# Rotary partners in a linear attention: VectorE's row shuffle in place of two projections, with a new order of the steps

## The diff under test

The two projections with swapped weights, their two SiLUs and the preparation of `wq_rot` and `wk_rot` go away. VectorE instead swaps the halves of each head in the activated q and k by one stream_shuffle each (`c ^ 4` within every 32 rows). GpSimd writes q and k times cosine into tiles of their own, multiplies the shuffled tiles by sine, and now makes the two sums that VectorE made. A sample has six bank uses, not eight. The order changes too. TensorE turns the gated output of the late sample before the projection of Q, not after both. VectorE takes the next sample's input-norm statistics behind the last masks, and its normalisation behind `gate_out`. GpSimd takes the late reciprocal root first, and places the values before the input norm's reciprocal root.

```diff
--- before.py
+++ after.py
@@ -419,11 +419,10 @@
         wq, wk, wv, wo, wg1, wg2, lnw, lnb = w.wq, w.wk, w.wv, w.wo, w.wg1, w.wg2, w.lnw, w.lnb
         cos, sin, causal, own_head, head_of_four = w.cos, w.sin, w.causal, w.own_head, w.head_of_four
         minus_half, v_heads, w_in, x_in, W_IN = w.minus_half, w.v_heads, w.w_in, w.x_in, w.W_IN
-        wq_rot, wk_rot = m.sb("wq_rot", [P, D]), m.sb("wk_rot", [P, D])
         wg1T, wg = m.sb("wg1T", [8, P]), m.sb("wg", [P, D])
 
         xn, hT = w.xn, m.sb("hT", [P, N])
-        act = {n: m.sb("act_" + n, [P, N]) for n in ("q", "q_rot", "k", "k_rot")}
+        act = {n: m.sb("act_" + n, [P, N]) for n in ("q", "q_rot", "q_cos", "k", "k_rot", "k_cos")}
         qr = [m.sb(f"qr{p}", [P, N]) for p in (0, 1)]
         kr = [m.sb(f"kr{p}", [P, N]) for p in (0, 1)]
         q_heads = m.sb("q_heads", [P, 2, J0, N])
@@ -445,6 +444,7 @@
         turned, hT_done, k_tok_done = S("turned"), S("hT_done"), S("k_tok_done")
         filled, emptied = [S("filled0"), S("filled1")], [S("emptied0"), S("emptied1")]
         cos_done, sin_done, rot_done, q_heads_done = S("cos_done"), S("sin_done"), S("rot_done"), S("q_heads_done")
+        swapped = S("swapped")
         v_heads_done = S("v_heads_done")
         energy_done, masked_done, av_done, gated_done = S("energy_done"), S("masked_done"), S("av_done"), S("gated_done")
         o_turned, stats2_done, moments2_done, ve2_done, rstd2_done, shift2_done = (
@@ -453,8 +453,8 @@
             S("on_done"), S("on_turned"), S("oT_done"), S("wo_g_done"), S("y_done"), S("x_done"))
 
 
-        USES = 4
-        Q, Q_ROT, K, K_ROT, V, GATE, KT, SUMS = range(2 * USES)
+        USES = 3
+        Q, K, V, GATE, KT, SUMS = range(2 * USES)
 
         fold = Fold(m, k, raw.w, raw, ps_p, emptied, B * USES)
 
@@ -475,12 +475,22 @@
             def _(eng):
                 eng.wait_ge(w_in, W_IN)
 
-                def turn_by_position(s, i):
+                def by_cosine(s, i):
                     name = "qk"[i]
-                    eng.wait_ge(emptied[0], nth(2 * i, s))
-                    eng.tensor_tensor(act[name][:, :], act[name][:, :], cos[:, :], ALU.mult).then_inc(cos_done, 1)
-                    eng.wait_ge(emptied[1], nth(2 * i + 1, s))
+                    eng.wait_ge(emptied[i], nth((Q, K)[i], s))
+                    eng.tensor_tensor(act[name + "_cos"][:, :], act[name][:, :], cos[:, :], ALU.mult).then_inc(cos_done, 1)
+
+                def by_sine(s, p, i, before):
+                    name = "qk"[i]
+                    eng.wait_ge(swapped, 2 * s + i + 1)
                     eng.tensor_tensor(act[name + "_rot"][:, :], act[name + "_rot"][:, :], sin[:, :], ALU.mult).then_inc(sin_done, 1)
+                    rot = (qr, kr)[i][p]
+                    eng.wait_ge(cos_done, 2 * s + i + 1)
+                    eng.wait_ge(sin_done, 2 * s + i + 1)
+                    if before is not None:
+                        eng.wait_ge(energy_done, before * 16 + 16)
+                        eng.wait_ge(av_done, before * T + T)
+                    eng.tensor_tensor(rot[:, :], act[name + "_cos"][:, :], act[name + "_rot"][:, :], ALU.add).then_inc(rot_done, 1)
 
                 def place_values(s, p):
                     eng.wait_ge(emptied[0], nth(V, s))
@@ -504,23 +514,26 @@
                 def step(s, front, late, ahead, p):
                     if late is not None:
                         gate_output(late)
-                    if front is not None:
-                        turn_by_position(front, 0)
                     if late is not None:
                         late_rstd(late)
                     if front is not None:
-                        turn_by_position(front, 1)
+                        by_cosine(front, 0)
+                        by_cosine(front, 1)
+                        by_sine(front, 1 - p, 0, late)
+                        by_sine(front, 1 - p, 1, late)
+                    if front is not None:
+                        place_values(front, 1 - p)
                     if ahead is not None:
                         w.norm_rstd(eng, k, ahead)
-                    if front is not None:
-                        place_values(front, 1 - p)
 
                 def late(s):
                     gate_output(s)
                     late_rstd(s)
 
-                turn_by_position(0, 0)
-                turn_by_position(0, 1)
+                by_cosine(0, 0)
+                by_sine(0, 0, 0, None)
+                by_cosine(0, 1)
+                by_sine(0, 0, 1, None)
                 place_values(0, 0)
                 raw.pool_setup(eng)
                 w.norm_rstd(eng, k, 1)
@@ -545,7 +558,7 @@
                         for t in range(T):
                             last = eng.matmul(ps_p[0][:, t * P:(t + 1) * P], hT[:, t * P:(t + 1) * P], wv[:, :], start=True, stop=True)
                     else:
-                        last = eng.matmul(ps_p[n % 2][:, :], {Q: wq, Q_ROT: wq_rot, K: wk, K_ROT: wk_rot, GATE: wg}[n][:, :], hT[:, :],
+                        last = eng.matmul(ps_p[n % 2][:, :], {Q: wq, K: wk, GATE: wg}[n][:, :], hT[:, :],
                                           start=True, stop=True)
                     last.then_inc(filled[n % 2], 1)
 
@@ -626,16 +639,14 @@
                     if front is not None:
                         turn(front, late)
                     carried(s, p)
+                    if late is not None:
+                        turn_gated(late, front)
                     if front is not None:
                         project(front, Q)
-                        project(front, Q_ROT)
-                    if late is not None:
-                        turn_gated(late, front)
                     energy(s, p, 1)
                     values(s, p, 0)
                     if front is not None:
                         project(front, K)
-                        project(front, K_ROT)
                     else:
                         fold.tensor_turn_queries(eng)
                         fold.tensor_turn_keys(eng)
@@ -672,15 +683,12 @@
                 warm(eng, k, ps_o, 0, 1)
                 eng.wait_ge(w_in, W_IN)
                 project(0, Q)
-                eng.wait_ge(w_ready, 1)
-                project(0, Q_ROT)
                 eng.transpose(ps_e[0][0:8, 0:P], wg1[:, :], k.ident[:, :]).then_inc(wg_t, 1)
                 project(0, K)
-                project(0, K_ROT)
                 eng.wait_ge(wg_c, 1)
                 eng.matmul(ps_e[1][:, 0:D], wg1T[:, :], wg2[:, :], start=True, stop=True).then_inc(wg_m, 1)
                 project(0, V)
-                eng.wait_ge(w_ready, 2)
+                eng.wait_ge(w_ready, 1)
                 project(0, GATE)
                 turn_k(0, 0)
                 sums(0, 0)
@@ -697,7 +705,7 @@
                 def bend(s, n):
                     eng.wait_ge(filled[n % 2], nth(n, s))
                     eng.wait_ge(rot_done, 2 * s)
-                    eng.activation(act[("q", "q_rot", "k", "k_rot")[n]][:, :], ps_p[n % 2][:, :], ACT.Silu).then_inc(emptied[n % 2], 1)
+                    eng.activation(act["qk"[n]][:, :], ps_p[n % 2][:, :], ACT.Silu).then_inc(emptied[n % 2], 1)
 
                 def part_heads(s, p, before):
 
@@ -739,9 +747,7 @@
                     if front is not None:
                         modulate(front)
                         bend(front, Q)
-                        bend(front, Q_ROT)
                         bend(front, K)
-                        bend(front, K_ROT)
                     else:
                         fold.scalar_queries(eng)
                     if late is not None:
@@ -763,13 +769,10 @@
 
                 modulate(0)
                 bend(0, Q)
-                bend(0, Q_ROT)
                 eng.wait_ge(wg_t, 1)
                 eng.activation(wg1T[:, :], ps_e[0][0:8, 0:P], ACT.Copy).then_inc(wg_c, 1)
                 bend(0, K)
-                bend(0, K_ROT)
                 eng.wait_ge(wg_m, 1)
-                eng.wait_ge(w_ready, 1)
                 eng.activation(wg[:, :], ps_e[1][:, 0:D], ACT.Copy).then_inc(w_ready, 1)
                 keep_values(0, 0)
                 keep_gate(0, 0)
@@ -781,22 +784,16 @@
             def _(eng):
 
                 eng.wait_ge(w_in, W_IN)
-                for src, rot in ((wq, wq_rot), (wk, wk_rot)):
-                    for half in (0, 1):
-                        of = lambda t, h: t[:, :].rearrange("p (n h r) -> p n h r", h=2, r=4)[:, :, h, :]
-                        last = eng.tensor_copy(of(rot, half), of(src, 1 - half))
-                last.then_inc(w_ready, 1)
 
                 def normalise(s):
                     eng.wait_ge(turned, s)
                     w.normalise(eng, k, s)
 
-                def rotate(s, p, i):
+                def swap_halves(s, i):
                     name = "qk"[i]
-                    eng.wait_ge(cos_done, 2 * s + i + 1)
-                    eng.wait_ge(sin_done, 2 * s + i + 1)
-                    rot = (qr, kr)[i][p]
```

(31 more changed lines are left out.)

## What the kernel has to compute

```python
def _layernorm(x, axis=-1, eps=1e-05):
    m = jnp.mean(x, axis=axis, keepdims=True)
    v = jnp.var(x, axis=axis, keepdims=True)
    return (x - m) / jnp.sqrt(v + eps)
...
    def _L0_attn_ref(x, Wq, Wk, Wv, Wo, Wg1, Wg2, ln_w, ln_b):
...
        B, N, EMBED, HEADS = (1, 256, 128, 16)
        HD = EMBED // HEADS
...
        def _rope(t):
            d = t.shape[-1]
            n = t.shape[-2]
            inv_freq = 1.0 / BASE ** (jnp.arange(0, d, 2, dtype=jnp.float32) / d)
            pos = jnp.arange(n, dtype=jnp.float32)
            ang = pos[:, None] * inv_freq[None, :]
            cos = jnp.concatenate([jnp.cos(ang), jnp.cos(ang)], axis=-1)
            sin = jnp.concatenate([jnp.sin(ang), jnp.sin(ang)], axis=-1)
            t1, t2 = (t[..., :d // 2], t[..., d // 2:])
            rot = jnp.concatenate([-t2, t1], axis=-1)
            return t * cos + rot * sin
        b, n, _ = x.shape
        q = jax.nn.silu(x @ Wq)
        k = jax.nn.silu(x @ Wk)
        v = x @ Wv
        split = lambda t: t.reshape(b, n, HEADS, HD).transpose(0, 2, 1, 3)
        q, k, v = (split(q), split(k), split(v))
        q = _rope(q)
        k = _rope(k)
        energy = jnp.einsum('bhnd,bhmd->bhnm', q, k)
        mask = jnp.tril(jnp.ones((n, n), dtype=energy.dtype))
        energy = energy * mask
        out = jnp.einsum('bhnm,bhmd->bhnd', energy, v)
        out = out.transpose(0, 2, 1, 3).reshape(b, n, EMBED)
        gate = jax.nn.sigmoid(x @ Wg1 @ Wg2)
        out = out * gate
        mu = out.mean(axis=-1, keepdims=True)
        var = ((out - mu) ** 2).mean(axis=-1, keepdims=True)
        out = (out - mu) / jnp.sqrt(var + EPS) * ln_w + ln_b
        return out @ Wo
```

## The kernel as it stood

| | before |
|---|---|
| median of 3 runs | 846.53 us (842.62 to 848.53) |
| the profiled execution | 848.71 us, its span 846.5 us |
| TensorE busy (matmul) | 761.2 us, 90% of the span |
| VectorE busy | 603.6 us, 71% |
| GpSimd busy | 437.2 us, 52% |
| ScalarE busy | 434.8 us, 51% |
| stretch from 80 to 100 us: TensorE, VectorE, ScalarE, GpSimd | 18.79, 16.76, 9.08, 9.29 us busy of 20 |
| granted TensorE clock there | 1.00 |

### Its profile

How to read it: one execution, slowest core, us unless ns; L and a number is a source line. 1 busy time by engine, 2 the same in 40 slices (tenths; PEclk the granted TensorE clock), 3 DMA queues, 4 the chain that set the end, 5 groups by cost and what they waited for, 6 DMA issues and landing times. The chain is left out here.

```text
span 846.5 us, 14831 instructions
## 1 busy us (share of the span) xinstructions
PE 761.2 (90%) x4902; PEld 496.2 (59%) x4902; DVE 603.6 (71%) x1377; ACT 434.8 (51%) x783; POOL 437.2 (52%) x450
## 2 busy tenths in 40 slices
PE   5889999986998997979999999999999999897886
PEld 3445555564897777945654555555655546343676
DVE  2687888775777745848677777788777776866773
ACT  1344444422445853313665657575856656563663
POOL 3645444301442933540484849486666858553353
PEclk9999999997999997998999999999999999998999
DMA  6310000002000000000000000000000000000012
GB/s 209 92 42 2 0 0 2 1 2 56 2 1 17 1 0 14 2 28 1 2 1 2 1 2 1 2 0 1 0 0 1 1 2 1 2 0 1 6 33 63
DMA packets 18661, 12.53 MB, mean 15 GB/s; under 512 B 4434, under 2 KB 17473, under 8 KB 18474
## 3 DMA queue, kind: packets, MB, share of 16 engines
q1 hardware_dynamic: 18218, 11.65, 4.6%
q0 software_dynamic: 384, 0.13, 0.1%
HBM read 9.53 MB, written 2.11 MB: 14 GB/s over the span
## 5 line engine op out<-in xcount | busy, mean ns | idle before, releaser
L1977 DVE TENSOR_REDUCE a_top<-a_ps_m 128x1 f32<-128x512 f32 x240 | 156.3, 664 | 58.2 <-PE a_ps_m L1733 57.7
L1895 ACT ACTIVATE a_expo<-a_ps_s 128x512 f32<-128x512 f32 x256 | 149.6, 603 | 71.7 <-PE a_ps_s L1743 67.0
L1683 POOL TENSOR_TENSOR a_expo_sum<-a_expo_sum,a_expo 128x512 f32<-128x512 f32 x106 | 139.9, 1320 | 15.4 <-ACT a_expo L1895 5.1
L1742 PE MATMUL a_ps_s<-a_q_both,a_key_hi 128*128 128x512 f32 x256 | 111.2, 435 | 1.9 <-ACT a_expo L1895 0.8
L1683 POOL TENSOR_TENSOR a_expo_sum<-a_expo 128x512 f32<-128x512 f32 x53 | 68.4, 1291 | 75.4 <-ACT a_expo L1895 75.4
L1733 PE MATMUL a_ps_m<-a_key_hi,a_q_hi 128*128 128x512 f32 x240 | 99.4, 414 | 7.9 <-DVE a_top L1977 5.0
L1743 PE MATMUL a_ps_s<-a_q_hi,a_key_lo 128*128 128x512 f32 x256 | 101.9, 398 | 0.0
L812 DVE TENSOR_TENSOR masked<-ps_e,causal 128x512 f32<-128x512 f32 x128 | 79.1, 679 | 11.7 <-PE ps_e L576 11.7
L1742 PEld LDWEIGHTS a_ps_s<-a_q_both,a_key_hi 128*128 128x128 f32 x256 | 48.5, 189 | 55.7 <-ACT a_expo L1895 41.0
L1946 DVE RECIPROCAL a_inverse<-a_total 128x64 f32<-128x64 f32 x128 | 66.7, 533 | 11.4 <-ACT a_total L1884 11.4
L1733 PEld LDWEIGHTS a_ps_m<-a_key_hi,a_q_hi 128*128 128x128 f32 x240 | 45.8, 191 | 32.9 <-DVE a_top L1977 13.7
(11 more groups left out here) (359 smaller groups left out, 1627.5 us busy)
## 6 DMA issues: line engine op xcount, KB each, us to landing
x<-in_L_attn_x_dram SPq DMA_DIRECT2D x8, 256.0 KB, 2.8
gates<-gate_scratch SPq DMA_DIRECT2D x1, 2048.0 KB, 7.1
out_dram<-x SPq DMA_DIRECT2D x8, 256.0 KB, 2.3
wmod<-in_L_wmod_dram SPq DMA_DIRECT2D x2, 384.0 KB, 4.1
f_wo<-in_L_attn_W_O_dram SPq DMA_DIRECT2D x1, 512.0 KB
z_w<-in_L_ffn_w_dram SPq DMA_DIRECT2D x2, 256.0 KB
cos<-in_cos_dram SPq DMA_DIRECT2D x1, 256.0 KB
sin<-in_sin_dram SPq DMA_DIRECT2D x1, 256.0 KB
```

Of the source, the lines that this page charges most:

```text
L1683: eng.tensor_tensor(expo_sum[:, h % RING, :], expo[:, h % RING, 0, :] if t == 1 else expo_sum[:, h % RING, :], expo[:, h % RING, t, :], AL ...
L1742: eng.matmul(ps_s[n % 2][:, :], key_hi[:, p, t * P:(t + 1) * P], q_both[:, p, h, :], start=True, stop=False)
L1895: eng.activation(expo[:, h % RING, t, :], ps_s[n % 2][:, :], ACT.Exp, scale=SCALE).then_inc(expo_done, 1)
L1977: eng.tensor_reduce(top[:, n:n + 1], rough_bank(n, back is None)[:, :], AX.X, ALU.max).then_inc(top_done, 1)
```

## On the chip

Change in run time: -1.1%.

The changed kernel takes 837.26 us (median of 4 runs, 834.31 to 839.58) against 846.74 us (median of 4 runs, 842.62 to 848.53). The ratio is 0.9887, with a 95% interval of 0.9857 to 0.9918, a gain of 1.1%. The profiled execution took 839.58 us, its span 837.7 us.

A forecast was written before the change was run, and what follows sets the result against it. TensorE was taken to bound the linear attention's step almost alone, VectorE second. Seven steps gaining 7 us, 1.4 us lost at the first sample and up to 1 us gained last made about 6 of 846.5: 840.5 us, range 835 to 847.

The forecast's parts named there:

- TensorE bounds the step almost alone: Linear attention's steady steps: TensorE goes from task to task nearly without a gap, in a step of 20.54 us.
- the second bound: VectorE in the linear attention's step: waits 1.69 us for the turned gated output; the change takes two sums from it.
- this 1.69 us gap: VectorE's wait per step for TensorE's turn of the gated output, behind both Q projections; most of it was to close.
- The loop that was to set the step: Chain through all engines from turn to turn in each linear attention step: about 19.5 us, a gain of 1.0 us.
- three GpSimd operations: In the step's loop after K and SiLU: cosine k, sine q and sum q, one after another, 1.27 us each.
- 1.0 us for each of seven steps: Gain of the linear attention's steps by the loop through all engines: 7 us over seven steps.
- the normalisation behind the gate: End of the step's loop: normalisation of 1.10 us, before done a whole mask group earlier, now stands behind the gate.
- six GpSimd operations in a row: First sample's rotation, running alone: six of 1.27 us from 19.16 end at 26.8, not 25.35, a loss of 1.4 us.
- The feared collision: Strongest opposing case: shuffle and GpSimd delay each other, 1.1 us on the loop each step; time about 850 us.
- The last step: Last step of the linear attention: was to gain up to 1 us.

## Looking back

### Why the prediction was right, and which of its terms were off

**Direction and range.** The forecast was 840.5 us (835 to 847) from 846.53; measured were 837.26 us, 1.1% less, ratio 0.9887 (0.9857 to 0.9918). It gave a gain over 1% a chance of 0.28 and one under 1% a chance of 0.61, so the less likely outcome came. Only 6.52 us of the 9.5 us between the medians (0.8%) are traced to the change, close to the 6 us that the forecast added up. The rest is not, so that the gain passed 1% is not shown to be the change's doing.

**Main cause, shown.** The linear attention's step is shorter because TensorE no longer computes two projections in it. TensorE's busy time in a step fell from 19.32 to 17.55 us and the step from 20.54 to 19.32. With both projections' work put back on TensorE and nothing else touched, the step was 20.86 us and the kernel 850.86 us, 1.0043 of the original (1.0016 to 1.007). The forecast said that TensorE bounds the step almost alone; that was right. It called VectorE the second bound; that was not: with two sums put back on VectorE, its busy time rose from 16.20 to 17.71 us a step and the step stayed at 19.33 us.

**VectorE's wait for the turned gated output.** The forecast said that most of this 1.69 us gap closes. It closed, but a closed gap is not a gain. In the original kernel the same reordering alone gave 0.9988 (0.9958 to 1.0018) and 0.07 us a step, since VectorE then stood 1.34 us in front of the next mask group, whose energies were still behind both Q projections, and TensorE's wait for oT (the late sample's normalised output) grew from 0.33 to 1.28 us. With the projections gone, putting the turn back behind the Q projection cost 0.31 us a step; that kernel took 841.44 us, of which 1.36 us against 837.26 are located in the steps. The order pays only once the work ahead of it is gone: 0.07 us alone, 0.31 us of the 1.22 together.

**The loop that was to set the step.** The forecast followed K, SiLU, three GpSimd operations, q_heads, the output projection and the gate, and got 19.5 us. The length was close (19.32), but one link was wrong: GpSimd's three operations do not hold q_heads. The q sum ended at 101.74 us and ScalarE's gate conversion, which stands ahead of q_heads in its queue, at 102.14 us. The q_heads copies follow the gate projection, not GpSimd. With the two sums back on VectorE the step stayed at 19.33 us, though GpSimd had one operation less in front of q_heads. The three operations took 4.12 us (97.62 to 101.74 us), not the forecast's 3.81, and still ended ahead of the gate conversion, so the 0.2 us by which the loop came out too long lie elsewhere in it; which term holds them is open. Forecast were 1.0 us for each of seven steps; the first gained 1.58 us, the next five 5.90 us together (1.22 each in the steady part), the seventh 1.00 us, in sum 8.48 us where 7 were forecast. The first step's 1.58 us make up for part of its late start (see the first sample).

**Why not all of TensorE's time came back.** Of 1.77 us, 1.21 reached the step; TensorE's idle time took the rest. The forecast named the normalisation behind the gate. It is one of two chains. The other goes through ScalarE, where oT waits behind the four copies into q_heads (2.55 us). With oT written ahead of q_heads, TensorE's wait of 1.28 us for oT vanished, and the step fell by 0.07 us only, since xn then waited for GpSimd's root of the variance. With the input statistics also moved back between mask groups 1 and 2 it fell to 18.83 us, 0.49 us less. What the statistics alone would bring, and what would remain without the delay of mask group 2, was not separated.

**The first sample.** Forecast: 1.4 us lost, six GpSimd operations in a row. Measured: the first turn of the pipelined steps came 1.96 us later. With the sums back on VectorE it came at 31.18 us, 2.08 us earlier than in the changed kernel and level with the original's 31.30. The mechanism was right. The row of GpSimd operations began at 20.00 us, not at 19.16, since the Q projection in front of it took 1.91 us and not 1.14; the trace's records of the clock explain that (see the last section), and the forecast had no term for it. Nor had it one for what the first step makes up: it was 1.58 us shorter than the original's (18.55 against 20.13 us), so at the second turn the changed kernel was only 0.38 us behind the original, and the sums on GpSimd had cost 1.17 us net.

**The shuffle.** The two were put at 0.6 to 0.8 us each; they took 0.73 and 0.77 us. The feared collision did not come: a shuffle from 97.97 us lasted 0.77 us in the midst of a GpSimd multiply from 97.62 to 98.90 us, and the multiply kept the 1.28 us that the other multiplies of that step took. The add that it replaces in VectorE's queue had lasted 1.79 us beside such a multiply. The Trainium skill, GPSIMD Engine Reference, section on the specifications, says that GpSimd shares its SBUF interfaces with VectorE and that the contention is with VectorE instructions in a two-port mode or with two SBUF inputs; by that rule the one-input shuffle is free of it, and the trace agrees. The Trainium skill, VectorE: DVE Perf Modes, "The perf-mode tier table", has the shuffle at the plain rate only, the same as an fp32 tensor_tensor; the trace agrees, 0.73 us beside 0.69 us for the add on the same tile.

**The end and the rest.** The last step was to gain up to 1 us. Of the 1.65 us gained from the seventh turn to the next stage, 1.00 belong to the seventh step. Behind the turn of `f_uq`, the weights that are prepared there for a later stage, that stretch took 24.75 us at a granted clock of 0.89 in the original and 24.10 us at 0.80 in the changed kernel, and 22.70 to 26.47 us in eight profiles, so no gain of the last step is shown. The original with only the turn moved took the same 25.18 us from the seventh turn to that place as the original, and then 26.47 us at 0.82. Up to that place the change gained 6.52 us where 6 were forecast: 8.48 in seven steps, not 7; 1.96 lost at the start, not 1.4; nothing shown in the last step, not up to 1. The other 3.0 us between the medians are not traced to the change. Code that it doesn't touch took 638.3 to 642.6 us in the eight profiles, and runs of one and the same kernel differ with the granted clock: the original took 842.66 us at a whole-kernel clock of 0.978 and 848.62 us at 0.970.

### What to carry to other kernels

Count an engine's removed work as gain only up to the point where the next chain ends: here 1.77 us less on TensorE gave 1.21 us, and TensorE's wait for oT grew from 0.33 to 1.28 us. A wait on a second engine that ends with the bounding engine's queue is not a gain by itself; closing it gave 0.07 us alone and 0.31 us after the bounding work was gone. Work moved to a slower idle engine can be free in the steady steps and still cost in the first one, where it runs alone (2.08 us at its end here, 1.17 us one step later). A gain is best read where both kernels had the same granted clock: 6.52 us of 9.5 here.

### What the runs showed of the hardware that was not expected

In these traces, of a VectorE add with two SBUF inputs and a GpSimd operation, the one that started first held the other up. In the original kernel such an add took 1.79 us beside a GpSimd multiply that had started 0.04 us earlier. With the gated output turned ahead of Q in that kernel, the add began 0.02 us before the multiply; the add kept its 0.68 us and the multiply took 1.80 us, not 1.27. In the changed kernel with the sums back on VectorE the same happened to GpSimd's copies of the values, 1.80 us for four, 1.00 us otherwise.

A granted clock of 1.00 in a row can also mean that the trace has no record of the clock yet. The first Q projection, a pair of matmuls that starts at about the same moment in all kernels, took 1.14 us in the original and 1.91 us in the changed kernel, as slow as the warm-up pair ahead of it (1.91 to 1.92 us in all). The rows show 1.00 on both sides, the first of the kernel before, the second of the changed one:

```profile
17.00:19.00 2.00, 2.00 (x5) 0.77 (x4) 0.00 (x0) 0.58 (x1) 0.00 (x0) 1.00 1.09 451
```

```profile
17.00:19.00 2.00, 2.00 (x3) 0.47 (x2) 0.00 (x0) 0.00 (x0) 0.00 (x0) 1.00 0.97 401
```

But the trace's first record of the clock, one at the full level, begins at 17.47 us in the original and at 20.00 us in the changed kernel, and the matmuls become fast at that moment in every kernel:

| kernel | first record of the clock, us | Q projection | K projection |
|---|---|---|---|
| the original | 17.47 | 1.14 | 1.07 |
| the original, with the gated output turned ahead of Q | 17.85 | 1.38 | 1.07 |
| changed, oT ahead of q_heads and the statistics back | 19.13 | 1.91 | 1.02 |
| changed, gated output turned behind Q | 19.77 | 1.91 | 1.26 |
| changed, sums on VectorE | 19.78 | 1.92 | 1.36 |
| the changed kernel | 20.00 | 1.91 | 1.41 |
| changed, oT ahead of q_heads | 20.52 | 1.91 | 1.63 |

With each of the two projections issued twice the record begins at 20.20 us; Q's four matmuls, nearly all ahead of it, took 3.42 us, and K's four, behind it, 1.88. So TensorE ran slowly until the first record. That this was the lower of its two levels, 1.2 GHz, is read from the durations, since a projection of 1.02 us at a recorded 1.00 takes 1.91 there. Why the full level came at 17.5 to 17.9 us in two profiles and at 19.1 to 20.5 us in six is open.
